# Cross attention of a decoder layer: reading the turned residual sum before its norm, and loading each weight on its own semaphore

## The chip, the cores and the metric

The kernel runs on one NeuronCore of a Trainium2 chip. The metric is the device time of one execution in microseconds (us). The five engines are named as in the profile: PE (TensorE: matrix products and transposes), DVE (VectorE), ACT (ScalarE), POOL (GpSimd) and SP (SyncE, which issues transfers). Each engine takes its instructions strictly in the order in which the program lists them, and engines wait for each other through semaphores.

## The reference

One decoder layer of width 128 on x of shape (4, 512, 128), so B = 4 batches of S = 512 rows, in float32. There are three blocks, each followed by a residual and a norm (post-norm):

```python
x = _layernorm(x + attn(x))      # causal self attention, 16 heads of 8, q and k normed
x = _layernorm(x + xattn(x, ctx))# cross attention, 8 heads of 64, context of 77 rows a batch, + bo
x = _layernorm(x + ffn(x))       # gated, hidden 352, fake-quantised: needs max|x| of ALL batches
# _layernorm(t) = (t - mean) / sqrt(var + 1e-5), without scale
# xattn: scores = (x Wq)(ctx Wk)^T / 8, softmax over 77, times ctx Wv, times Wo, + bo
```

The feed-forward block scales by the largest element of the whole x, so it starts only when the last batch has left the cross attention.

## The kernel before, in words

**Self attention.** A unit is four heads of one batch; 16 units make 48 steps `scores:0` to `scores:47` (three steps a unit: key tile 0, key tiles 1 and 3 together, key tile 2). In a step PE writes scores of up to 512 columns for four heads into the four-bank PSUM tile `ring` (`scores`, L978 to L992), ACT takes the exponent of all of it into `PT` (L494, or L497 for the third, shorter step of a unit), POOL sets the masked triangle to zero (`mask`, L427 and L431) and PE multiplies by the values (`av`, L994 to L1005). `ring` has one copy: PE can't write the scores of step n + 1 before ACT has read those of step n, so between two steps PE does other work.

**Everything else is that other work.** `qkv` (products of the turned input `xT` with `w_qkv`), `qk_stats` and `qk_norm` (norm of q and k: DVE, POOL for the power -1/2, DVE), `qkT` (turn them, copied by ACT and DVE to `qkf`), `spread` (one head per 32-row strip: by POOL, for the first q by ACT), `bound` and `guard` (a check on the size of the scores, with a branch on a loaded value), `o_copy`, `o_turn`, `o_full` (the heads' outputs gathered, normed and turned into `o_full`).

**From self to cross attention, per batch n.** `w_out` (L1081): four products of `o_full` with `w_out_sb`, rows on the partitions; `residual1` (L714) adds x on DVE, takes the four tiles' means and variances; POOL takes the power (L456, `rstd1`); `norm1` (L823): DVE norms the four tiles of `X`; `x1T` (L1089): PE turns them by four transposes; ACT copies them to `x1T` in `late` (L533). Then `cross` (L1096, two per tile of 128 rows): PE multiplies the turned tile by the folded matrix `A`, DVE subtracts the row maximum (`less_max`, L779), ACT takes the exponent (`cross_exp`, L540), DVE sums and inverts (`cross_sum`, L828), POOL multiplies (L457), PE turns the weights (`pT`, ACT copies), PE multiplies by the folded values (`cross_out`), DVE adds to `X` (L835). `stats2` and `norm2` close a batch.

**Preparation.** `prep:0` to `prep:3` make K of the context (wk), `prep:4` to `prep:11` fold Wq with K into `A` (copied by ACT, L512), `prep:12` to `prep:15` make V (wv), `prep:16` to `prep:23` fold V with Wo; DVE copies those into a buffer, which SP stores to DRAM and loads again in another layout (L351). `fw_quant` and `fwT` quantise and turn the feed-forward weights; `fwT:2` is the last.

**What sets the order.** One table written out by hand, `STEPS` (L223): a list of steps that every engine walks, taking from it those that it has a part in, in that order. Small products share three PSUM banks in rotation (`take`, L946): a step waits until the step that held its bank three small steps earlier has been read. Behind `o_full:3` the four banks of `ring` join the rotation.

**Loads.** SP and ACT each issue transfers in order. The five loads of the cross attention's inputs (context, wk, wq, wv, wo) are issued by ACT behind `w_qkv` and two small ones and count on one semaphore, `cw_in`; `prep:0` waits for all five (L1009).

## Time and profile before

| | us |
|---|---|
| runs shown | 297.53, 295.83, 298.0 (median 297.53) |
| the profiled execution | 297.42 |
| its span, first to last instruction | 295.7 |

| engine | busy us | share of span | instructions |
|---|---|---|---|
| PE (products) | 214.3 | 72% | 1697 |
| DVE | 187.2 | 63% | 558 |
| ACT | 142.5 | 48% | 171 |
| POOL | 103.6 | 35% | 142 |

The first score step starts at 27.75 us, the last ends near 193 us, cross attention of the last batch ends near 234 us, and the feed-forward block takes the rest. Transfers at the start: xT in four parts of 256 KB, w_qkv 192 KB, context 154 KB, wk, wq, wv and wo 256 KB each, w_out 64 KB, x in four parts of 256 KB.

How to read it: an engine's busy share over the whole span mixes stretches with different limits, so what counts is, stretch by stretch, which engine never rests and whom the others wait for. In a timeline, "[0.66 <-issue]" behind a row says how long the engine was idle just before it and what ended that. "x8" says how many instructions are merged in the row; a float32 product is two instructions.

### The profile page before, as it was taken

To read this page: it belongs to the slowest core of one execution; us is meant where nothing else is said; L and a number is where in the kernel's file an instruction comes from. 1 tells how busy PE (TensorE), PEld (TensorE's weight loads), DVE (VectorE), ACT (ScalarE), POOL (GpSimd) and SP (SyncE) were. 2 spreads that over 40 slices of the span, in tenths; PEclk is the share of its full clock that TensorE was granted. 3 is DMA by queue.
4 is the path that set the end of the run, shared out by engine and by line. 5 is a ranking of instruction groups with operands and counts; after the bars stand their busy time and mean duration, and the time that the engine had idled before them with its cause. 6 is when DMAs were issued, how large, how long until landed. Compare 5 with 4: busy or idle time off the path is not lost.

```text
span 295.7 us, 4763 instructions
## 1 busy us (share of the span) xinstructions
PE 214.3 (72%) x1697; PEld 119.9 (41%) x1697; DVE 187.2 (63%) x558; ACT 142.5 (48%) x171; POOL 103.6 (35%) x142
## 2 busy tenths in 40 slices
PE   2596999989989979999997999983666155533110
PEld 1262455444445543534663535652456011113110
DVE  1727544436888849898717347554493668878982
ACT  2064556635776745457676445830133054435432
POOL 6204522285444864245945314440033100000211
PEclk9989999999999999999999799996599655555555
DMA  6900014304000000000000000000000000000112
GB/s 183 298 2 1 2 45 121 95 25 126 13 3 0 2 3 0 2 0 2 1 2 0 2 0 2 0 2 1 0 1 2 0 0 0 0 0 1 35 37 71
DMA packets 12372, 7.99 MB, mean 27 GB/s; under 512 B 696, under 2 KB 11452, under 8 KB 12348
## 3 DMA queue, kind: packets, MB, share of 16 engines
q1 hardware_dynamic: 11096, 6.28, 7.6%
q10 hardware_dynamic: 1252, 1.40, 1.5%
q8 instruction: 14, 0.23, 0.3%
q14 instruction: 10, 0.08, 0.1%
HBM read 5.37 MB, written 2.31 MB: 26 GB/s over the span
## 4 chain that ended last, share of the span: by engine, by line
PE 42%; DVE 26%; ACT 12%; issue 10%; POOL 4%; DMA 3%; ACTq 1%; POOLq 0%; DVEq 0%
PE ring L989 11%; PE avb L1001 6%; ACT PT L494 6%; PE banks L1100 5%; PE banks L1118 4%; PE banks L957 3%; DMA wo_sb<-in_L_xattn_Wo_dram 3%; DVE X L641 3%; DVE ssum L832 2%; ACT PT L497 2%; DVE stat L635 2%; PE banks L1017 2%; PE banks L1025 2%; DVE spread_qk L891 2%; DVE hmaxs L894 2%
## 5 line engine op out<-in xcount | busy, mean ns | idle before, releaser
L494 ACT ACTIVATE PT<-ring 128x2048 f32<-128x2048 f32 x32 | 60.1, 1877 | 38.9 <-PE ring L989 38.9
L989 PE MATMUL ring<-spread_qk 32*128 32x256 f32 (+3 forms) x512 | 48.4, 470 | 6.7 <-ACT PT L494 3.8
L1001 PE MATMUL avb<-PT,v_aug 128*32 128x256 f32 (+3 forms) x512 | 41.8, 441 | 0.7 <-issue 0.7
L989 PEld LDWEIGHTS ring<-spread_qk 32*128 32x128 f32 x512 | 22.0, 184 | 28.4 <-issue 13.8
L431 POOL TENSOR_SCALAR_AFFINE_SELECT PT<-PT 128x512 f32<-128x512 f32 x32 | 20.5, 643 | 29.9 <-ACT PT L494 23.5
L427 POOL TENSOR_SCALAR_AFFINE_SELECT PT<-PT 128x512 f32<-128x512 f32 x32 | 19.9, 645 | 19.5 <-ACT PT L494 19.5
L472 POOL TENSOR_TENSOR rstd<-mv,neg_half 128x4 f32<-128x4 f32 x4 | 4.0, 1007 | 55.1 <-DVE mv L631 55.1
L497 ACT ACTIVATE PT<-ring 128x1024 f32<-128x1024 f32 x16 | 16.4, 1025 | 11.5 <-PE ring L989 11.4
L1001 PEld LDWEIGHTS avb<-PT,v_aug 128*32 128x32 f32 x512 | 12.8, 109 | 18.2 <-issue 13.2
L461 POOL TENSOR_TENSOR s<-s,srec 128x616 f32<-128x616 f32 x12 | 14.6, 1216 | 15.6 <-DVE srec L834 15.6
L1100 PE MATMUL banks<-folded,late 128*128 128x308 f32 x54 | 18.6, 453 | 1.1 <-DVE o_nat L710 0.7
L1065 PE MATMUL banks<-w_qkv_sb,xT 128*128 128x384 f32 x32 | 14.9, 587 | 5.2 <-DMA w_qkv_sb<-in_L_attn_W_qkv_dram 5.2
L1118 PE MATMUL banks<-folded,late 128*128 128x128 f32 (+1 forms) x120 | 16.0, 281 | 1.9 <-DVE X L837 1.2
L786 DVE TENSOR_REDUCE smax<-banks 128x4 f32<-128x308 f32 x27 | 12.6, 466 | 6.3 <-PE banks L1100 6.3
L1118 PEld LDWEIGHTS banks<-folded,late 128*128 128x128 f32 (+1 forms) x120 | 14.5, 191 | 5.2 <-ACT late L556 2.6
L1149 PE MATMUL ring<-folded,wgT 128*128 128x512 bf16 (+1 forms) x24 | 12.0, 627 | 5.8 <-ACT folded L563 4.5
L641 DVE TENSOR_SCALAR X<-X,mv,rstd 128x128 f32<-128x128 f32 x32 | 12.4, 450 | 6.1 <-POOL rstd L465 3.4
L1162 PE MATMUL banks<-wdT,folded 128*128 128x128 bf16 (+1 forms) x48 | 5.8, 312 | 13.6 <-DVE folded L905 13.6
L414 POOL TENSOR_SCALAR spread_qk<-qkf,k_cols,member 128x512 f32<-128x512 f32 x16 | 12.2, 769 | 9.2 <-DVE qkf L666 9.2
L837 DVE TENSOR_TENSOR X<-banks,X 128x128 f32<-128x128 f32 x14 | 3.9, 279 | 16.8 <-PE banks L1118 16.8
L570 ACT ACTIVATE PT<-ring,gscale 128x512 f32<-128x512 f32 (+1 forms) x12 | 8.2, 685 | 11.1 <-PE ring L1149 11.1
L591 ACT ACTIVATE X<-X,shift,rstd 128x128 f32<-128x128 f32 x16 | 6.6, 482 | 13.6 <-DVE shift L924 13.6
(165 smaller groups left out, 404.5 us busy)
## 6 DMA issues: line engine op xcount, KB each, us to landing
xT<-in_x_turned_dram SPq DMA_DIRECT2D x4, 256.0 KB, 6.2
X<-in_x_dram SPq DMA_DIRECT2D x4, 256.0 KB, 9.6
folded<-vo_d SPq DMA_DIRECT2D x4, 256.0 KB
out_dram<-X SPq DMA_DIRECT2D x4, 256.0 KB, 2.3
vo_d<-late SPq DMA_DIRECT2D x2, 308.0 KB
vo_d<-s SPq DMA_DIRECT2D x2, 308.0 KB
wk_sb<-in_L_xattn_Wk_dram ACTq DMA_DIRECT2D x1, 256.0 KB, 6.4
wqT<-in_wq_turned_dram ACTq DMA_DIRECT2D x1, 256.0 KB, 6.9
```

Of the source, the lines that this page charges most:

```text
L427: last = pool.affine_select(out=v, in_=v, pattern=[[0, G], [1, P]], compare_op=ALU.is_ge, fill=0.0, base=0, channel_multiplier=-1)
L431: last = pool.affine_select(out=v, in_=v, pattern=[[0, G], [1, P]], compare_op=ALU.is_ge, fill=0.0, base=0, channel_multiplier=-1)
L461: pool.tensor_tensor(pr, pr, srec[:, :].unsqueeze(2).broadcast_to([P, CH, M]), ALU.mult).then_inc(p2_ready, 1)
L494: nc.scalar.activation(PT[:, u % NPT, :, 512 * r:512 * r + 512], ring[:, :, :], ACT.Exp).then_inc(probs_ready, 1)
L497: nc.scalar.activation(PT[:, u % NPT, :, COL[2]:COL[2] + 256], ring[:, :, 0:256], ACT.Exp).then_inc(probs_ready, 1)
L641: last = v.tensor_scalar(view, view, mv[:, j, 0:1], rstd[:, j:j + 1], ALU.subtract, ALU.mult)
L786: after(v.tensor_reduce(smax[:, a, :], sc, AX.X, ALU.max))
L989: last = pe.matmul(ring[:, i, col:col + S - kt * P], km[32 * i:32 * i + 32, b % 2, j, kt * P:(kt + 1) * P], qm[32 * i:32 * i + 32, b % 2, ...
L1001: last = pe.matmul(avb[32 * i:32 * i + 32, kt * P:S], v_aug[:, b % 2, kt, v0:v0 + 2 * VW], PT[:, u % NPT, i, COL[kt]:COL[kt] + S - kt * P] ...
L1065: pe.matmul(take("qkv", n)[:, 0:3 * D], xT[:, n * P:(n + 1) * P], w_qkv_sb[:, :], start=True, stop=True).then_inc(qkv_psum, 1)
L1100: pe.matmul(take("cross", n)[:, 0:CM // 2], x1T[:, t * P:(t + 1) * P], A[:, b, a * (CM // 2):(a + 1) * (CM // 2)], start=True, stop=True). ...
L1118: last = pe.matmul(work[:, 0:D], p2T_of(n)[0:r, c, :], VO[0:r, b, c, :], start=(c == 0), stop=(c == CHUNKS - 1))
```

## The change

The diff has four parts that belong together, and a new order.

1. **Cross attention reads the sum ahead of its norm.** Since the norm subtracts a row's mean and divides by its deviation, the change subtracts from Wq (held as `wqT`, 128 x 4 x 128) its mean over the 128 inputs, on the chip (`centre`, on DVE: a sum over 512 columns to 4, a product by 1/128, a subtraction of 512 columns). The row's mean then drops out of the scores, and 1/deviation (`rstd1`, a column for each tile of 128 rows) enters as the scale of the exponent. The step `x1T` (four transposes, ACT copy) goes; `rT` comes: one product of 512 columns, w_out turned against `o_full`, and a DVE addition of the turned input `xT` in place. `norm1` stays, as X is still needed normed for the residual; it moves to just before the first `cross_out` of its batch.
2. **Loads.** wk and wv move from ACT's queue to SP's, third and fourth there; w_out and the second part of xT follow. On ACT context and wq come straight behind w_qkv. Each has its own semaphore, and each prep step waits for what it reads.
3. **Waits.** `prep:4` waits for `wq_ready` (the centring); `cross_exp` for `rstd1`; the first `less_max` for the stores of the folded values, which ACT's first `x1T` copy waited for; the first `cross_out` of a batch for `norm1`; `o_full`'s copy for the last reader, `rT`.
4. **The table** is replaced as a whole. `fwT:2` moves from the middle (after `scores:28`) behind `scores:47`.

```diff
-            qkv:0 qkv:1 qkv:2 qkv:3 qk_stats:0 prep:0 prep:1 prep:2 prep:3 prep:4 prep:5 qk_norm:0 prep:6 prep:7
-              prep:8 prep:9 prep:10 prep:11 qkT:0 qkT:1 bound_in:0 prep:12 bound:0 prep:13 qkv:4 qkv:5 spread:0
-              guard:0 mask:0
-            scores:0 qkv:6 qkv:7
...
-            scores:39 mask:38 o_turn:5 o_full:2 mask:39
-            scores:40 mask:40 w_out:2 av:36
-            scores:41 av:37 mask:41
-            scores:42 mask:42 norm1:2 av:38 x1T:2 av:39 cross_exp:8 cross:16 cross:17 av:40 av:41 cross_sum:8
...
-            scores:47 cross_out:11 mask:47 av:43 av:44 av:45 o_copy:7 av:46 stats2:2 norm2:2 av:47 o_turn:7
-              o_full:3 w_out:3 norm1:3 x1T:3 cross:24 cross:25 cross_exp:12 cross_exp:13 cross:26 cross:27
...
+            qkv:0 qkv:1 qkv:2 qkv:3 prep:0 prep:1 qk_stats:0 prep:2 prep:3 prep:4 prep:5 prep:6 prep:7 prep:8
+              qkT:0 qk_norm:0 spread:0 qkT:1 prep:9 bound_in:0 prep:10 prep:11 bound:0 qkv:4 guard:0
+            scores:0 qkv:5 prep:12 qkv:6
+            scores:1 mask:0 av:0 mask:1 qkv:7 mask:2 mask:3 mask:4
+            scores:2 qk_stats:1 prep:13
...
+            scores:12 o_turn:1 qkv:10 qkv:11 o_full:0
+            scores:13 mask:13 rT:0 w_out:0 qk_stats:2 mask:14 cross:0 mask:15
+            scores:14 cross:1 av:12 qk_norm:2
+            scores:15 av:13 cross_sum:0 mask:16 cross:2 cross:3 cross_exp:0
...
+            scores:40 o_turn:5 av:36 av:37 o_full:2
+            scores:41 rT:2 w_out:2 mask:41 mask:42
+            scores:42 cross:16 cross:17 cross_sum:8 av:38 cross:18 cross_exp:8
...
+            scores:47 cross_out:11 av:43 stats2:2 av:44 norm2:2 av:45 av:46 av:47 o_turn:7 o_copy:7 fwT:2
+              o_full:3 rT:3 w_out:3 cross:24 cross_exp:12 cross:25 cross:26 cross_exp:13 cross:27 cross_sum:12
+              cross:28 cross_exp:14 cross:29 cross_sum:13 cross:30 pT:24 cross:31 cross_exp:15 pT:25 cross_sum:14
+              pT:26 cross_sum:15 norm1:3 cross_out:12 pT:27 pT:28 pT:29 cross_out:13 pT:30 pT:31 cross_out:14
...
@@ SP
             sp.dma_start(scale_col[:, :], qk_scales).then_inc(scale_in, 16)
+            sp.dma_start(wk_sb[:, :], wk).then_inc(wk_in, 16)
+            sp.dma_start(wv_sb[:, :], wv).then_inc(wv_in, 16)
+            sp.dma_start(xT[:, S:2 * S], x_turned[:, S:2 * S]).then_inc(xT_in[1], 16)
...
@@ ACT
             act.dma_start(w_qkv_sb[:, :], w_qkv).then_inc(w_in, 16)
+            act.dma_start(ctxT[:, :], ctx_turned).then_inc(ctx_in, 16)
+            act.dma_start(wqT[:, :, :], wq_turned).then_inc(wq_in, 16)
...
-                elif kind == "x1T":
-                    act.wait_ge(x1T_psum, n + 1)
...
-                    nc.scalar.activation(x1T[:, :], bank("x1T", n), copy).then_inc(x1T_ready, 1)
                 elif kind == "cross_exp":
                     act.wait_ge(s2_ready, 2 * n + 2)
-                    nc.scalar.activation(s2_of(n), s2_of(n), ACT.Exp).then_inc(s2_exp, 1)
+                    act.wait_ge(rstd1_ready, n // T + 1)
+                    nc.scalar.activation(s2_of(n), s2_of(n), ACT.Exp, scale=rstd1[:, n:n + 1]).then_inc(s2_exp, 1)
@@ DVE
+            def centre():
+                dve.wait_ge(wq_in, 16)
+                after(v.tensor_reduce(wq_mean[:, :], wqT[:, :, :], AX.X, ALU.add))
+                after(v.tensor_scalar(wq_mean[:, :], wq_mean[:, :], 1.0 / D, None, ALU.mult))
+                v.tensor_tensor(wqT[:, :, :], wqT[:, :, :], wq_mean[:, :].unsqueeze(2).broadcast_to([P, 4, D]),
+                                ALU.subtract).then_inc(wq_ready, 1)
...
+                elif kind == "prep" and n == 4:
+                    centre()
...
+                elif kind == "rT":
+                    dve.wait_ge(rT_psum, n + 1)
+                    v.tensor_tensor(xT[:, n * S:(n + 1) * S], bank("rT", n), xT[:, n * S:(n + 1) * S],
+                                    ALU.add).then_inc(rT_ready, 1)
...
                 elif kind == "cross_out":
+                    if n % T == 0:
+                        dve.wait_ge(x1_ready, n // T + 1)
@@ PE
-                    pe.wait_ge(cw_in, 16 * 5)
+                    pe.wait_ge(ctx_in, 16)
+                    pe.wait_ge(wk_in, 16)
...
+                    if n == 4:
+                        pe.wait_ge(wq_ready, 1)
...
-                    turn(take("x1T", n), [X[:, n * T + t, :] for t in range(T)]).then_inc(x1T_psum, 1)
+                elif kind == "rT":
+                    pe.wait_ge(of_ready, n + 1)
+                    pe.wait_ge(w_out_in, 16)
+                    pe.matmul(take("rT", n), w_out_sb[:, :], o_full[:, :], start=True, stop=True).then_inc(rT_psum, 1)
...
-                    pe.wait_ge(x1T_ready, b + 1)
-                    pe.matmul(take("cross", n)[:, 0:CM // 2], x1T[:, t * P:(t + 1) * P],
+                    pe.wait_ge(rT_ready, b + 1)
+                    pe.matmul(take("cross", n)[:, 0:CM // 2], xT[:, tile * P:(tile + 1) * P],
```

## Rows read from the trace of the kernel before

**Rows 1.** Windows: stretch, us, busy (count) of five engines, granted clock, DMA share, GB/s.
```profile
0.00:5.20 5.20, 0.00 (x0) 0.01 (x1) 0.09 (x2) 0.43 (x1) 4.02 (x16) 1.00 0.49 135
5.20:7.90 2.70, 2.68 (x4) 1.51 (x5) 1.44 (x9) 1.06 (x2) 1.10 (x2) 1.00 0.98 311
27.75:197.00 169.25, 156.04 (x1437) 85.56 (x1441) 108.43 (x337) 101.18 (x100) 81.66 (x109) 0.99 0.07 20
197.00:211.00 14.00, 6.43 (x48) 4.32 (x38) 6.01 (x21) 1.79 (x3) 2.30 (x3) 0.65 0.00 1
```

**Rows 2.** Waits of PE, 27.75 to 197 us: us in total, times, longest.
```profile
PE ring L989 <- ACT PT L494: 3.8, 10, 0.6
PE banks L957 <- DVE o_nat L710: 2.9, 3, 1.7
...
PE banks L1100 <- DVE o_nat L710: 0.7, 1, 0.7
```

**Rows 3.** Timeline, 0 to 30 us: start, us, engine, line, idle before it.
```profile
5.22 5.25 PE L1065 MATMUL banks<-w_qkv_sb,xT 128*128 128x384 f32 x8 [5.22 <-DMA w_qkv_sb<-in_L_attn_W_qkv_dram]
...
12.50 1.65 POOL L448 TENSOR_TENSOR rstd<-mv,neg_half 128x8 f32<-128x8 f32 x1 [6.14 <-DVE mv L631]
...
13.62 3.98 PE L1017 MATMUL banks<-ctxT,wk_sb 128*128 128x308 f32 x8 [3.14 <-DMA wo_sb<-in_L_xattn_Wo_dram]
14.18 2.14 DVE L641 TENSOR_SCALAR qk<-qk,mv,rstd 128x128 f32<-128x128 f32 x8 [1.77 <-POOL rstd L448]
...
17.53 3.83 PE L1020 MATMUL banks<-kvT,wqT 64*128 64x308 f32 x16
...
22.61 2.56 ACT L510 ACTIVATE spread_qk<-qkf,q_cols 128x512 f32<-128x512 f32 x4
...
25.63 1.45 PE L1065 MATMUL banks<-w_qkv_sb,xT 128*128 128x384 f32 x4
...
27.75 1.14 PE L989 MATMUL ring<-spread_qk 32*128 32x512 f32 x8 [0.66 <-issue]
```

**Rows 4.** Groups by line: count, busy us, mean ns of one.
```profile
L913 DVE TENSOR_TENSOR X<-X,PT 128x512 f32<-128x512 f32 x4 | 2.8, 692 | 0.1
```

**Rows 5.** Timeline, 117 to 130 us.
```profile
123.56 0.33 PE L1041 MATMUL banks<-identb,wk_sb 128*128 128x128 bf16 x3
...
123.72 0.44 PE L1043 MATMUL banks<-wqT,ones 128*128 128x128 f32 x2
...
124.54 2.07 DVE L641 TENSOR_SCALAR X<-X,mv,rstd 128x128 f32<-128x128 f32 x4 [0.21 <-POOL rstd L456]
...
125.05 1.22 POOL L427 TENSOR_SCALAR_AFFINE_SELECT PT<-PT 128x512 f32<-128x512 f32 x2
...
126.66 0.66 PE L957 MATMUL banks<-ident,X 128*128 128x128 f32 x4 [0.28 <-DVE X L641]
```

**Rows 6.** Timeline, 194 to 242 us.
```profile
200.60 0.66 PE L957 MATMUL banks<-ident,o_nat 128*128 128x128 f32 x4 [0.92 <-DVE o_nat L710]
...
201.95 2.08 PE L1086 MATMUL banks<-w_out_sb,o_full 128*128 128x128 f32 x8 [0.69 <-ACT o_full L532]
204.06 0.69 DVE L717 TENSOR_TENSOR X<-banks,X 128x512 f32<-128x512 f32 x1 [3.51 <-PE banks L1086]
...
206.11 0.17 DVE L631 TENSOR_SCALAR mv<-mv 128x4 f32<-128x4 f32 x1
206.36 1.01 POOL L456 TENSOR_TENSOR rstd<-mv,neg_half 128x4 f32<-128x4 f32 x1 [7.33 <-DVE mv L631]
207.41 1.12 DVE L641 TENSOR_SCALAR X<-X,mv,rstd 128x128 f32<-128x128 f32 x4 [1.13 <-POOL rstd L456]
...
210.38 4.47 PE L1100 MATMUL ring<-folded,late 128*128 128x308 f32 x8 [0.69 <-ACT late L539]
...
211.81 0.48 DVE L786 TENSOR_REDUCE smax<-ring 128x4 f32<-128x308 f32 x1 [3.29 <-PE ring L1100]
...
227.93 0.29 DVE L837 TENSOR_TENSOR X<-banks,X 128x128 f32<-128x128 f32 x1 [2.14 <-PE banks L1118]
```

More of the change, by code:

```diff
@@ L232, in decoder_kernel @@
-            scores:5 mask:5 mask:6 mask:7 prep:19 mask:8 mask:9 prep:20
-            scores:6 qkT:2 av:4
-            scores:7 qkT:3 av:5 prep:21 bound_in:1
-            scores:8 o_copy:0 prep:22 mask:10
-            scores:9 av:6 o_turn:0 mask:11
-            scores:10 av:7 av:8 bound:1
-            scores:11 av:9 spread:1 av:10 mask:12 av:11 prep:23 o_turn:1 o_copy:1 qkv:8 guard:1 o_full:0
-            scores:12 w_out:0 mask:13 qkv:9 norm1:0
-            scores:13 mask:14 qkv:10 qkv:11 av:12 qk_stats:2 mask:15
@@ L249, in decoder_kernel @@
-            scores:22 cross_sum:3 pT:4 mask:22 cross_out:1 mask:23 av:20
-            scores:23 pT:5 guard:2 mask:24 av:21
-            scores:24 cross_out:2 pT:6 pT:7 fwT:1 cross_out:3
-            scores:25 stats2:0 o_copy:3 av:22 av:23 fw_quant:2
-            scores:26 mask:25 norm2:0 av:24 o_turn:3
-            scores:27 qkv:12 o_full:1 mask:26 qkv:13 w_out:1 qkv:14
-            scores:28 mask:27 norm1:1 qkv:15 fwT:2 mask:28 qk_stats:3 mask:29 av:25
-            scores:29 av:26 x1T:1 av:27 cross:8 cross:9
@@ new lines, in decoder_kernel @@
+            scores:18 norm1:0 cross_out:0 mask:18 o_turn:2 bound:2 spread:2 cross:4
+            scores:19 mask:19 guard:2 cross:5 pT:2
+            scores:20 av:18 fw_quant:0 cross_exp:2 cross_sum:2 pT:3 mask:20 mask:21
+            scores:21 cross:6 cross:7 cross_out:1 fw_quant:1
+            scores:22 cross_exp:3 cross_sum:3 pT:4 fwT:0 av:19 mask:22
+            scores:23 mask:23 mask:24 av:20 av:21 pT:5
+            scores:24 cross_out:2 fwT:1 mask:25 mask:26 pT:6 pT:7
+            scores:25 cross_out:3 stats2:0 fw_quant:2 o_copy:3 av:22 av:23
@@ new lines, in decoder_kernel @@
+            scores:26 qkv:12 norm2:0 o_turn:3
+            scores:27 av:24 av:25 mask:27 qkv:13
+            scores:28 qkv:14 o_full:1 qkv:15 mask:28 mask:29 w_out:1
+            scores:29 rT:1 qk_stats:3 mask:30 av:26
+            scores:30 cross:8 cross_exp:4 cross:9 qk_norm:3 cross_sum:4 av:27
+            scores:31 cross:10 o_copy:4 av:28 av:29 cross:11
+            scores:32 qkT:6 mask:31 qkT:7 norm1:1 cross_sum:5 cross_exp:5 bound_in:3
+            scores:33 mask:32 av:30 pT:8 pT:9 o_turn:4
@@ L287, in decoder_kernel @@
         ORDER = order()
-        SMALL = ("qkv", "qkT", "bound", "guard", "o_turn", "o_full", "w_out", "x1T", "cross", "pT",
+        SMALL = ("qkv", "qkT", "bound", "guard", "o_turn", "o_full", "w_out", "rT", "cross", "pT",
                  "cross_out", "prep", "fwT")
```

96 lines of the change are left out of this document (43 added, 53 removed).

## The prediction

> **What bounds the kernel now.** I read the windows first, to cut the span into stretches with one limit each; then the waits of PE in the longest of them; then the timelines of the two ends, instruction by instruction. Up to `scores:0` at 27.75 us [rows 3] the engines hand one chain to each other and none is full. From there to 197 us PE is busy 156.0 of 169.25 us [rows 1]: PE is the bound, and what is left to win is its 13.2 us of rest. The largest named parts of that rest are 3.8 us before scores (ACT still reads `ring`) and 2.9 + 0.7 us in which small steps wait for DVE's `o_nat` [rows 2]. From 197 to 211 us PE works only 6.4 of 14 us [rows 1]: this is the last batch's walk from self to cross attention, where nothing lies beside the chain. In it the norm is the long part: from the product with w_out at 201.95 to the first `cross` at 210.38, 8.4 us, of which DVE's sum, statistics, POOL's power, the norm, four transposes and a copy take all but the product itself [rows 6]. What follows 234 us is not touched.
>
> **The head.** `qkv:0` to `qkv:3` end at 5.22 + 5.25 = 10.47 as before [rows 3]. Then PE waited 3.1 us for the last of five loads and started `prep:0` at 13.62. Now it needs context and wk. Ahead of them and with them travel xT's first part 256, w_qkv 192, context 154 and wk 256 KB, 858 KB; counting wq and wv in full, 1370 KB. The core had moved 135 x 5.2 + 311 x 2.7 = 1540 KB by 7.9 us [rows 1], so all of this is in before 10.47, whichever queue brings it. (Were it not, `prep:0` could wait until 13.6 at most: at most 3 us given back.)
>
> `prep:0` to `prep:3` cost 3.98 us at the slow clock, which the durations show (0.50 us for 308 columns, against 3.83 / 16 = 0.24 from 17.5 us on [rows 3]: the two levels, 1.2 and 2.4 GHz. The granted clock reads 1.00 from 5.2 to 7.9 us [rows 1], where 384 columns take 0.656, twice what they should then; I go by the durations). So they end at 14.45, or 12.4 at the fast clock. Beside them DVE, free at about 12.45 (POOL's power starts at 12.50 [rows 3]), does the centring: a sum over 512 columns and a subtraction of 512 columns, each priced at the 0.69 of a 512-column DVE instruction [rows 4], a small one at 0.17 [rows 6] and three hand-offs of 0.05: `wq_ready` at 14.15. Behind it on DVE waits `qk_norm:0`, 2.14 us. It could not start before 14.18 anyway, as POOL's power ends only then [rows 3], so it is done at 16.3 with the centring as without. Behind `prep:4` on PE waits everything else of the head. Five folding steps at 0.48 (eight took 3.83) run from about 14.3 to 16.7; the two turns take 0.65 each, the price of four transposes [rows 6]. ACT's copy of q (at most 0.64, a quarter of the 2.56) runs from 17.35 to 18.0, its four spreads end at 20.55, and the last three copies of the folding, at 0.48 each, at 22.0. The check on the scores stands behind these copies, since it needs the banks that they free; POOL's spread of k runs beside ACT. With one `qkv` tile (0.72, half of the 1.45) between, and the 0.66 of the branch [rows 3], `scores:0` starts at about 22.9: **4.85 us earlier**. Not all is a gain: `qkv:5`, `prep:12` and `prep:13` slide behind it, where PE is full: 0.72 + 2 x 0.48 = **1.7 back**. Bounds of the head: if the folding runs at the slow clock too, 2.4 worse.
>
> One price has no row: the subtraction reads two SBUF operands while POOL's power (12.50 to 14.15) runs. The same form with POOL idle took 0.69 [rows 4]; DVE's norm of four tiles took 1.12 alone [rows 6] but 2.07 beside POOL's masks [rows 5]. So it lies between 0.69 and being held until POOL ends, 0.8 later. I take 0.69, the row of its own form and size, and keep the 0.8 for the range. The Trainium skill (SBUF — State Buffer, Who interferes with whom) says that DVE and GpSimd share one port pair, that a DVE instruction with two SBUF inputs competes with a GpSimd one that reads SBUF, and that the later one is fully blocked. By that rule this edit costs the 0.8, and the time would be 289.1 instead of the one below; the stretched norm agrees with a lock, but for another form.
>
> **The middle.** Out: three of four turns of `x1T` (0.66 each [rows 5]) and `fwT:2` (0.33 + 0.44 [rows 5], 0.7 with their overlap). In: three `rT`. 384 columns cost 1.45 / 4 = 0.36 an instruction [rows 3], so 512 cost 0.48, and two make 0.97: +0.9 for three. Net on the full engine: **+0.2**. ACT loses three copies, DVE gains three additions of 0.69 [rows 6]; DVE is busy 108 of 169 us and ACT 101 [rows 1], so both at nothing, as long as neither runs ahead of PE in a step: else up to 2.1 us for DVE.
>
> The rest is the new table's. `o_turn` and `o_full`, which stood side by side for batch 2 and made PE wait for DVE, now have two `av` or `qkv` steps between them in batches 0 to 2; between `rT` and `cross` stand `w_out` or a scores step. That takes away the causes of most of the 2.9 + 0.7 us. New stalls of a hand-made order can't be read from here, so of these and the 3.8 before scores I count **2.5**, a third; bounds: 6 gained (most of what [rows 2] names), 4 lost (as much again as PE now waits for ACT).
>
> **The tail.** `rT:3` starts where w_out's product did, 201.95. The clock there is at its lower level (granted 0.65 on average from 197 to 211 us [rows 1]), w_out's eight instructions taking 2.08 [rows 6], so I take 0.656 x 512 / 384 = 0.87 an instruction [rows 3], 1.75 in all, to 203.7; DVE adds (0.69) beside `w_out:3`, which ends at 205.8. `cross:24` starts then, 4.6 earlier. But on DVE `residual1` stands ahead of the first row maximum: from 204.06 to 206.28 it took 2.22 [rows 6], so the maximum starts at 208.05 instead of 211.81: **3.7 gained**. The wait that is added on ACT, for `rstd1`, ends at 208.05 + 0.25 + 1.0 = 209.3, ahead of the second half's subtraction at 210.1; nothing but the chain is queued behind it. `norm1:3`, 1.12 [rows 6], moves behind the last sum on DVE, where the last product's addition waited 2.14 for PE [rows 6]: hidden. `fwT:2` fits PE's rest of 0.92 before `o_full:3` [rows 6]: nothing, 0.7 if not. At the full clock (1.75 falls to 0.97, 2.08 to 1.04) up to 1.8 more.
>
> **The sum**, against the profiled execution's 297.42: -4.85 + 1.7 + 0.2 - 2.5 - 3.7 = -9.15, so **288.3 us** (what lies around the span, 1.7, is left as it is). That execution stands 0.1 below the median of the three.
>
> **Rivals.**
> *The new order rests as much or more* (0.16). PE is full in the middle; a table that loses 0 to 4 us there gives 290.8 to 294.8. For it: the 3.8 us before scores are ten waits of at most 0.6 [rows 2], so much of the rest is spread thin, and a new order has its own. Against: the `o_nat` waits are taken apart.
> *More than counted* (0.14): all named rest goes (6 us instead of 2.5) and the clock in the tail stays full for lack of the long rest (1.8 more): 288.3 - 3.5 - 1.8 = 283.0.
> *Slower: DVE's backlog blocks the banks* (0.06). `cross` now follows on `rT` with one product between, but the row maximum that frees its bank stands on DVE behind `residual1` and the statistics: 2.22 us, and two more instructions of 0.48 [rows 6], 3.2 in all. PE blocks at the third small step after it. If it waits that out in each of three batches, and the table wins nothing, the time is 290.8 + 9.6 = 300.4. It decides where PE comes back to the bank sooner than DVE gets there. For it: in the tail DVE is the later one, as above. Against: in batches 0 to 2 two scores steps (1.14 each [rows 3]), two `av` of as many columns and a `cross` lie between, some 5 us.
> *The loads don't come sooner* (within the forecast's own range): 3 us, by the bound above.
>
> The forecast, 284 to 292 with its own bounds, has 0.64. For a range that leaves out 2 in 10: from 283.5 to 294. A change of under 1%, 3 us, can't be told from none: faster by more than that needs less than 294.5. All of the forecast, of the rival above it nearly all but the top, and the larger gain: 0.87; within: 0.09; slower: 0.04.
>
> **What would show it.** `prep:0` right behind `qkv:3`, with no rest; the subtraction of `centre` at 0.69 or stretched; `scores:0` near 22.9; PE's rest from there to 197 near 10 us, with the `o_nat` waits gone; no PE waits on `less_max` around `cross`; from `rT:3` to the first maximum 6.1 us instead of the 9.9 from w_out before. Wrong would be: folding steps at 1.0 us instead of 0.48, PE rest of over 14 us in the middle, or a wait of `cross_exp` for POOL.

## The result, and the profile after

The changed kernel takes **279.43 us** (median of 10 runs, 278.80 to 280.16) against 297.0 for the kernel before on the same chip (295.04 to 298.0): a ratio of 0.9415 [0.9393, 0.9437]. The forecast was 288.3, from 283.5 to 294.0. The direction was right, the size was not: 18 us instead of 9, beyond the range and beyond the rival that hoped for more (283.0).

The profiled execution took 279.14 us, its span 277.4. I cut both spans at the same four events: the first score step, the end of the last `av`, the first row maximum of the last batch's cross attention, and the last maximum ahead of the feed-forward block.

| stretch | before | after | change | forecast |
|---|---|---|---|---|
| head: start to `scores:0` | 27.75 | 24.05 | -3.70 | -4.85 |
| middle: to the end of the last `av` | 170.56 | 160.70 | **-9.86** | -0.6 |
| walk: to the first row maximum | 13.50 | 7.81 | -5.69 | -3.7 |
| to the end of cross attention | 22.30 | 23.25 | +0.95 | 0 |
| feed-forward | 61.59 | 61.59 | 0 | 0 |
| sum | 295.7 | 277.4 | -18.3 | -9.15 |

(The middle's forecast is 1.7 + 0.2 - 2.5.) The windows of the kernel before, then of the one after; columns as in [rows 1]:

```profile
27.75:198.31 170.56, 157.35 (x1457) 86.04 (x1457) 109.03 (x340) 101.18 (x100) 82.33 (x109) 0.99 0.07 20
198.31:211.81 13.50, 5.93 (x24) 4.41 (x24) 5.40 (x19) 1.79 (x3) 1.63 (x2) 0.61 0.00 1
211.81:234.11 22.30, 12.80 (x74) 9.97 (x73) 15.41 (x45) 5.70 (x12) 5.87 (x5) 0.88 0.00 1
```

```profile
24.05:184.75 160.70, 156.35 (x1452) 85.47 (x1452) 106.54 (x345) 100.69 (x97) 81.51 (x109) 0.99 0.07 21
184.75:192.56 7.81, 5.93 (x32) 4.38 (x33) 5.47 (x20) 1.19 (x2) 0.62 (x1) 1.00 0.00 0
192.56:215.81 23.25, 13.04 (x69) 10.78 (x67) 17.20 (x49) 6.18 (x12) 6.88 (x6) 0.74 0.00 1
```

In the middle PE is busy 157.35 us before and 156.35 after. Its **rest**, length less busy, falls from 13.21 to 4.35 us: 8.9 of the 9.9 us. In the walk PE is busy for 5.93 us in both, but in the second it runs 32 instructions in that time instead of 24, at a granted clock of 1.00 instead of 0.61. Behind it the clock is lower than before, 0.74 against 0.88, and 0.95 us goes back.

A second profile of the changed kernel (e12_after_again, span 278.1) shows how far these rows repeat. The rest in the middle is 4.36 there and the walk 7.82, so both repeat. The head is 23.21, the middle 162.75 with PE busy for 158.39, and the end of cross attention 22.68: these rows move by 0.6 to 2 us from one execution to the next, with the clock (`qkv:0` to `qkv:3` took 4.21 us there and 5.46 here). A difference of that size in one of them, between two profiles, shows nothing by itself.

What is left of the waits of PE in the middle (us in total, times, longest), to be read against [rows 2]:

```profile
PE ring L1001 <- ACT PT L494: 0.9, 2, 0.8
PE ring L1001 <- ACT PT L497: 0.7, 2, 0.5
PE banks L1120 <- DVE X L849: 0.6, 1, 0.6
PE banks L1105 <- ACT o_full L533: 0.6, 1, 0.6
```

The waits for `o_nat` (3.6 before) are gone. Those for ACT's exponent were 3.8, and 2.2 more for the short step, which [rows 2] leaves out:

```profile
PE ring L989 <- ACT PT L497: 2.2, 7, 0.6
```

They are down to 0.9 and 0.7, so the two kinds together give 8.0 of the 8.9 us. None is on `less_max`: the rival of DVE's backlog did not come.

The head after, against [rows 3] (start, us, engine, line):

```profile
6.43 5.46 PE L1084 MATMUL banks<-w_qkv_sb,xT 128*128 128x384 f32 x8 [6.43 <-POOL v_aug L408]
...
11.68 2.62 PE L1036 MATMUL banks<-ctxT,wk_sb 128*128 128x308 f32 x8
...
13.91 1.65 POOL L450 TENSOR_TENSOR rstd<-mv,neg_half 128x8 f32<-128x8 f32 x1 [7.56 <-DVE mv L627]
...
14.65 0.69 DVE L723 TENSOR_TENSOR wqT<-wqT,wq_mean 128x512 f32<-128x512 f32 x1
...
15.40 2.46 PE L1039 MATMUL banks<-kvT,wqT 64*128 64x308 f32 x10 [1.10 <-DVE wqT L723]
15.60 2.14 DVE L637 TENSOR_SCALAR qk<-qk,mv,rstd 128x128 f32<-128x128 f32 x8 [0.25 <-POOL rstd L450]
...
24.05 2.09 PE L1001 MATMUL ring<-spread_qk 32*128 32x512 f32 x8 [0.20 <-issue]
```

`prep:0` follows on `qkv:3` without rest, and the centring's subtraction takes 0.69. But `qkv:0` starts at 6.43, not 5.22. The walk, against [rows 6]:

```profile
185.96 0.33 PE L1060 MATMUL banks<-identb,wk_sb 128*128 128x128 bf16 x3
...
187.04 0.66 PE L969 MATMUL banks<-ident,o_nat 128*128 128x128 f32 x4 [0.48 <-DVE o_nat L706]
...
188.38 1.13 PE L1111 MATMUL banks<-o_full,w_out_sb 128*128 128x512 f32 x2 [0.69 <-ACT o_full L533]
...
189.34 1.05 PE L1105 MATMUL banks<-w_out_sb,o_full 128*128 128x128 f32 x8
...
192.56 0.48 DVE L790 TENSOR_REDUCE smax<-ring 128x4 f32<-128x308 f32 x1
...
202.77 2.50 PE L1138 MATMUL banks<-folded,PT 128*128 128x128 f32 x10 [0.41 <-ACT PT L552]
```

From the start of `rT:3` to the first maximum there are 4.18 us (forecast 6.1), as product and w_out run at full clock: 1.05 for w_out's eight instructions, which took 2.08 before. `fwT:2` (L1060) sits in the time in which PE waits for `o_nat`, 0.48 of rest instead of 0.92. Behind the walk the first product with the folded values, L1138 (`cross_out:12`), pays the slow clock instead: 2.50, where the same ten instructions took 1.28 to 1.38 in the middle.

### The profile page after: what moved, and what is told of

It reads as the page before. It is cut to its first block, busy times and chain, and to the rows that moved or that the text cites. A ratio compares the mean times of both kernels' runs of the same rounds, so it can differ in the third digit from the quotient of the medians.

```text
span 277.4 us, 4765 instructions
## 1 busy us (share of the span) xinstructions
PE 211.3 (76%) x1689; PEld 118.6 (43%) x1689; DVE 186.4 (67%) x565; ACT 141.8 (51%) x167; POOL 102.8 (37%) x142
## 4 chain that ended last, share of the span: by engine, by line
PE 52%; DVE 21%; issue 10%; POOL 8%; ACT 7%; POOLq 0%; ACTq 0%; DVEq 0%
PE ring L1001 13%; PE avb L1013 10%; PE banks L1084 5%; PE banks L1138 5%; PE banks L1120 4%; PE banks L969 4%; PE banks L1044 2%; DVE spread_qk L903 2%; DVE hmaxs L906 2%; POOL s L463 2%; DVE X L637 2%; DVE smax L790 2%; PE banks L1111 2%; DVE ssum L842 1%; PE banks L1105 1%
## 5 line engine op out<-in xcount | busy, mean ns | idle before, releaser
L1001 PE MATMUL ring<-spread_qk 32*128 32x256 f32 (+3 forms) x512 | 49.0, 474 | 2.6 <-ACT PT L494 0.9
L1013 PE MATMUL avb<-PT,v_aug 128*32 128x256 f32 (+3 forms) x512 | 40.4, 438 | 0.0
L433 POOL TENSOR_SCALAR_AFFINE_SELECT PT<-PT 128x512 f32<-128x512 f32 x32 | 20.3, 643 | 25.8 <-ACT PT L494 19.4
L429 POOL TENSOR_SCALAR_AFFINE_SELECT PT<-PT 128x512 f32<-128x512 f32 x32 | 19.5, 634 | 19.5 <-ACT PT L494 19.5
L1084 PE MATMUL banks<-w_qkv_sb,xT 128*128 128x384 f32 x32 | 16.1, 620 | 6.5 <-POOL v_aug L408 6.4
L1120 PE MATMUL banks<-folded,xT 128*128 128x308 f32 x54 | 18.6, 453 | 0.7 <-DVE X L849 0.6
L1138 PEld LDWEIGHTS banks<-folded,late 128*128 128x128 f32 (+1 forms) x120 | 14.5, 191 | 4.0 <-ACT late L552 2.8
L1138 PE MATMUL banks<-folded,late 128*128 128x128 f32 (+1 forms) x120 | 16.1, 281 | 0.1
L637 DVE TENSOR_SCALAR X<-X,mv,rstd 128x128 f32<-128x128 f32 x32 | 10.9, 405 | 3.4 <-POOL rstd L467 3.4
```

Source lines behind the costliest of these rows:

```text
L429: last = pool.affine_select(out=v, in_=v, pattern=[[0, G], [1, P]], compare_op=ALU.is_ge, fill=0.0, base=0, channel_multiplier=-1)
L433: last = pool.affine_select(out=v, in_=v, pattern=[[0, G], [1, P]], compare_op=ALU.is_ge, fill=0.0, base=0, channel_multiplier=-1)
L637: last = v.tensor_scalar(view, view, mv[:, j, 0:1], rstd[:, j:j + 1], ALU.subtract, ALU.mult)
L1001: last = pe.matmul(ring[:, i, col:col + S - kt * P], km[32 * i:32 * i + 32, b % 2, j, kt * P:(kt + 1) * P], qm[32 * i:32 * i + 32, b % 2, ...
L1013: last = pe.matmul(avb[32 * i:32 * i + 32, kt * P:S], v_aug[:, b % 2, kt, v0:v0 + 2 * VW], PT[:, u % NPT, i, COL[kt]:COL[kt] + S - kt * P] ...
L1084: pe.matmul(take("qkv", n)[:, 0:3 * D], xT[:, n * P:(n + 1) * P], w_qkv_sb[:, :], start=True, stop=True).then_inc(qkv_psum, 1)
```

## The experiments

The question is what made the middle's rest go. Four readings: A, the new path (no norm between w_out and `cross`) and the new order each take away waits, and the gains add; B, the order alone did it; C, the path alone did it; D, neither does alone, since the old path does not allow the new order. Then, what a wait costs in all; and what the head and the end are worth.

### Path and order, one without the other

**e2_old_table**: the new path and loads, walked in the order of before, with `rT` where `x1T` stood.

```diff
-            scores:13 mask:13 rT:0 w_out:0 qk_stats:2 mask:14 cross:0 mask:15
-            scores:14 cross:1 av:12 qk_norm:2
+            scores:12 w_out:0 mask:13 qkv:9 norm1:0
+            scores:13 mask:14 qkv:10 qkv:11 av:12 qk_stats:2 mask:15
+            scores:14 rT:0
...
```

> The changed kernel (new path, new loads, centring) walked in the order of the kernel before, with rT standing where x1T stood and nothing else moved. Theory order (the middle's 9.9 us come from the new table): PE's rest between scores:0 and the end of the last av stays near 13 us as before, and the time is 292 to 296. Theory path (they come from taking the norm out of the chain between self and cross attention): rest of 6 us or less, time 284 to 288.

Measured: 294.19 us, ratio 0.9939 [0.9893, 0.9985]. The middle is 171.57 long with 14.04 of rest. Its waits of PE:

```profile
PE ring L1003 <- ACT PT L496: 3.9, 10, 0.6
PE banks L971 <- DVE o_nat L708: 2.9, 3, 1.7
PE ring L1003 <- ACT PT L499: 1.8, 7, 0.5
PE banks L1122 <- DVE xT L836: 1.7, 2, 1.1
```

These are the waits of before, with 1.7 for the new addition in x1T's place. **The path alone wins nothing in the middle.** It does shorten the walk, to 11.38.

**e3_old_path**: the path and loads of before in the new order; `norm1` stands behind w_out, `x1T` and the first `cross` one step later than `rT` and `cross` do.

```diff
-            scores:13 mask:13 rT:0 w_out:0 qk_stats:2 mask:14 cross:0 mask:15
-            scores:14 cross:1 av:12 qk_norm:2
-            scores:15 av:13 cross_sum:0 mask:16 cross:2 cross:3 cross_exp:0
+            scores:13 mask:13 w_out:0 qk_stats:2 norm1:0 mask:14 mask:15
+            scores:14 av:12 qk_norm:2 x1T:0
+            scores:15 cross:0 cross:1 av:13 cross_exp:0 cross_sum:0 mask:16 cross:2
...
```

> The kernel before (norm first, x1T turned, old loads) walked in the order of the new table; only norm1 stands right behind w_out, x1T one score step later, and the first cross steps of batches 0 to 2 behind it, one step later. Theory order: PE's rest in the middle falls to 7 us or less, time 286 to 290 (tail still 13.5 us from the last av to the first row maximum). Theory path: rest of 11 us or more, time 293 to 297.

Measured: 294.34 us (291.22 to 299.02), ratio 0.9954 [0.9910, 0.9998]; the profile is of the execution of 291.22. Rest in the middle: 12.78.

```profile
PE banks L955 <- DVE X L639: 5.3, 3, 2.6
PE ring L987 <- ACT PT L492: 1.8, 4, 0.9
PE ring L987 <- ACT PT L495: 1.6, 3, 0.7
PE banks L1098 <- ACT late L537: 1.4, 2, 0.7
```

`o_nat` is gone here too, and ACT's exponent is down from 6.0 to 3.4. In their place PE waits 5.3 for the norm (`X`) and 1.4 for the copy behind it (`late`). **The order alone wins no rest either: what it frees, the norm takes.** (This profile's middle is 2.9 us shorter than before, but 2.5 of that is PE's busy time, in the fastest of ten executions.)

**e11_old_path_later** gives that norm one more step of time (the lines taken away are those of e3_old_path).

```diff
-            scores:14 av:12 qk_norm:2 x1T:0
-            scores:15 cross:0 cross:1 av:13 cross_exp:0 cross_sum:0 mask:16 cross:2
+            scores:14 av:12 qk_norm:2
+            scores:15 av:13 x1T:0 mask:16
+            scores:16 cross:0 cross:1 av:14 av:15 qkT:4 mask:17 cross_exp:0 cross_sum:0
...
```

> As e3 (the kernel before in the new table, norm first, old loads), but with x1T and all first cross steps of batches 0 to 2 one further score step later, so that the norm has time. If the norm's chain needs only room in the table: PE's rest in the middle falls from 12.8 to 7.5 us or less, time 286 to 290. If room for it costs elsewhere (cross attention of a batch starts later and piles up behind the last scores): rest or the walk behind the last av grows, time 292 to 296.

Measured: 298.18 us, ratio 1.0037 [0.9983, 1.0091]; rest 12.94.

```profile
PE banks L955 <- DVE s L789: 2.1, 1, 2.1
...
PE banks L955 <- POOL s L459: 1.8, 2, 1.1
PE banks L1072 <- ACT late L549: 1.7, 1, 1.7
...
PE banks L955 <- DVE X L639: 1.4, 2, 0.7
```

The norm's wait falls from 5.3 to 1.4, and the steps that were pushed back (`cross` and its softmax) come due in a heap: `s` on POOL and DVE, `late`. The sum of rest stays. So, us of PE's rest in the middle:

| | path of before | new path |
|---|---|---|
| order of before | 13.21 | 14.04 |
| new order | 12.78 and 12.94 | **4.35** |

(Which way the loads are issued does not matter here: 4.39 in e1_old_loads, 13.34 in e4_loads_alone.) A, B and C fall; D stands: alone -0.4 and +0.8, together -8.9. The length of the middle says the same: 170.56 before, 171.57 with the new path alone, 167.63 and 172.41 with the new order alone, 160.70 and 162.75 with both. What is not shown is that no order at all would suit the old path; two placements were tried, by hand.

### Putting the dependency back, and moving o_full by hand

**e5_rT_waits_norm**: the changed kernel, with w_out ahead of `rT`, and `rT` made to wait for the power of the norm, which it doesn't need.

```diff
-            scores:13 mask:13 rT:0 w_out:0 qk_stats:2 mask:14 cross:0 mask:15
+            scores:13 mask:13 w_out:0 rT:0 qk_stats:2 mask:14 cross:0 mask:15
...
+                    pe.wait_ge(rstd1_ready, n + 1)
                     pe.wait_ge(w_out_in, 16)
```

> The changed kernel, same work and same table, but rT:n made to wait for rstd1 of its batch (POOL's power), as the turned tiles had to; for that w_out:n stands just ahead of rT:n. Theory path (the new order can be this tight only because nothing of the norm stands between o_full and cross): each of batches 0 to 2 makes PE wait for residual1, statistics and the power, 3.3 us less what lies between, so PE's rest in the middle grows from 4.4 to 10 to 13 us, the last batch's walk from 7.8 to 10 to 11 us, time 288 to 292. Theory order (the table alone makes the middle): rest of 6.5 us or less, time 282 to 285 through the last batch alone.

Measured: 301.8 us, ratio 1.0155 [1.0116, 1.0194], well above what I had put down. The waits themselves came as meant, three of up to 3.45 us and 9.9 in all: rest 15.76, 11.4 more, where I had expected 6 to 9 more. But PE is also busy 164.20 instead of 156.35 us, 7.8 more for the same products. Timeline of PE at the third, and windows behind the first and third:

```profile
172.66 2.05 PE L1112 MATMUL banks<-o_full,w_out_sb 128*128 128x512 f32 x2 [3.45 <-issue]
174.63 2.09 PE L1001 MATMUL ring<-spread_qk 32*128 32x512 f32 x8
```

```profile
74.00:78.00 4.00, 4.00 (x16) 1.35 (x19) 1.70 (x6) 1.02 (x1) 2.28 (x2) 0.50 0.00 0
...
172.60:180.00 7.40, 7.34 (x24) 2.65 (x24) 2.50 (x5) 1.88 (x1) 1.19 (x2) 0.57 0.00 0
```

The score step of 8 instructions takes 2.09; at full clock it took 1.14 [rows 3]. Granted clock: 0.50 and 0.57. **A rest of some 3.3 us in a full stretch cost its length, and 2.6 us more** (7.8 / 3) in slow products. My expectation had most of the first and nothing of the second.

**e10_side_by_side**: the changed kernel with `o_full:2` directly behind `o_turn:5`, without the two `av` between.

```diff
-            scores:40 o_turn:5 av:36 av:37 o_full:2
+            scores:40 o_turn:5 o_full:2 av:36 av:37
```

> The changed kernel with one step moved: o_full:2 directly behind o_turn:5, as in the order before, instead of behind two av steps. Prices that piece of the order: if such neighbours cost what the trace of before showed, PE rests 1.2 to 1.8 us more and, if the clock falls with it as after the waits of e5, works slower for some us: time 280.5 to 282.5. If the two av steps only moved the wait elsewhere: 279.4 plus or minus 0.4.

> The changed kernel itself, beside the other three on the same chip: 279.4 by all theories. For the comparison with e9 and e10, and to see how far scores:0, PE's rest and the last batch's walk differ between two profiled executions of the same program.

Measured in one call: 284.08 us, ratio 0.9577 [0.9540, 0.9615]; the changed kernel again 279.2, 0.9430 [0.9404, 0.9456]. One step moved costs 4.9 us in the medians, 4.3 between the two profiled executions (of which 0.95 is a later `scores:0`). PE there, then the like product in the changed kernel:

```profile
156.17 0.66 PE L969 MATMUL banks<-ident,o_nat 128*128 128x128 f32 x4 [1.64 <-DVE o_nat L706]
156.76 3.62 PE L1013 MATMUL avb<-PT,v_aug 128*32 128x512 f32 x24
```

```profile
148.34 2.36 PE L1013 MATMUL avb<-PT,v_aug 128*32 128x512 f32 x32
```

The wait is the one of [rows 2], 1.6 us. Behind it 24 instructions take 3.62 (0.15 each), where 32 take 2.36 (0.07); in e12_after_again the same 24 take 1.93. The middle is 3.31 us longer than there: 1.61 rest, 1.70 busy, and those 24 instructions are all of the busy part (3.62 - 1.93 = 1.69). The kernel before has the same pattern at its third batch:

```profile
162.47 0.66 PE L957 MATMUL banks<-ident,o_nat 128*128 128x128 f32 x4 [1.73 <-DVE o_nat L710]
...
164.46 2.08 PE L1086 MATMUL banks<-w_out_sb,o_full 128*128 128x128 f32 x8
```

**e13_one_step** and **e14_three_steps**: the kernel before, with `o_full` taken away from `o_turn` in batch 2, and in batches 0 to 2.

```diff
-            scores:39 mask:38 o_turn:5 o_full:2 mask:39
-            scores:40 mask:40 w_out:2 av:36
-            scores:41 av:37 mask:41
+            scores:39 mask:38 o_turn:5 mask:39
+            scores:40 av:36 o_full:2 mask:40
+            scores:41 w_out:2 av:37 mask:41
```

> The kernel before, old path and loads, with one step of its order moved: in batch 2 o_full:2 stands behind the next scores step and av:36 instead of directly behind o_turn:5 (w_out:2 one step later with it). Face value theory (a rest of PE costs what it lasts): the 1.7 us wait goes, the kernel before gets 1.5 to 2 us faster, about 295. Clock theory (the rest also drops the granted clock, 0.50 from 164.5 to 167 us, and costs about as much again): 3 to 4 us faster, 292.5 to 294. If the wait only moves: within 0.7 us of the kernel before.

> As e13, and o_full put apart from o_turn in batches 0 and 1 too (one scores step, one qkv step between). The waits for o_nat in the middle, 3.6 us in all, should go. Face value: 3 to 3.6 us faster than the kernel before, 293 to 294. Clock theory: only batch 2's wait was long enough to drop the clock, so 5 us: 291 to 292.5.

Measured: 298.63 us, ratio 1.0068 [1.0028, 1.0108], and 305.45, ratio 1.0275 [1.0179, 1.0372]. Both expectations of a gain fell: 0.7% and 2.7% slower, not faster; of what I had put down for e13_one_step, "if the wait only moves" comes nearest. (The profiled execution of e13_one_step stands 1.7 us above its median, that of e14_three_steps 4.2 below; only their waits are read.) PE's rest in the middle is 15.35 and 18.83 us, against 13.21. Waits of PE, e13_one_step, then e14_three_steps:

```profile
PE ring L989 <- ACT PT L494: 5.7, 12, 1.5
PE banks L957 <- DVE X L641: 2.8, 2, 2.5
```

```profile
PE banks L957 <- DVE X L641: 6.2, 3, 2.7
PE ring L989 <- ACT PT L494: 5.4, 11, 1.5
```

The long `o_nat` wait is gone, as meant. In its place PE waits 2.8, and 6.2, for the norm `X` (0.3 before), and more for the exponent (5.7 and 5.4, before 3.8). In the old path `o_turn`, `o_nat`, `o_full`, w_out, sum, statistics, power, norm, `x1T` and `cross` are one chain with a place in the order for each; moved back at its head, it is late at its foot. That is the reason for D, as far as these orders show it: **wherever `o_full` was moved back with the norm in the chain (e3, e11, e13, e14), the rest that it freed came back behind it.** An old path with all of its later steps set anew by hand was not run.

### The head

**e1_old_loads**: the changed kernel with the transfers issued as before, `prep:0` waiting for all five. **e4_loads_alone**: the kernel before with only the new issue and semaphores.

```diff
-                    pe.wait_ge(ctx_in, 16)
-                    pe.wait_ge(wk_in, 16)
+                    for loaded in (ctx_in, wk_in, wq_in, wv_in, wo_in):
+                        pe.wait_ge(loaded, 16)
```

> The changed kernel with the loads issued as in the kernel before (wk and wv back on ACT's queue, the two small ones ahead of the context) and prep:0 waiting for all five; path and table stay the new ones. If the own semaphores carry the head: qkv:0 starts again near 5.2 us instead of 6.4, prep:0 near 13.6 instead of 11.7, scores:0 near 26 instead of 24.05, and the time is 281 to 282 against 279.4. If they carry nothing (the centring or the norm of q and k sets the head's end): scores:0 within 0.5 us of 24.05 and 279.4. The middle's rest on PE stays near 4.4 us by both.

> The kernel before with nothing changed but the loads: issued as in the changed kernel, each on its own semaphore, prep steps waiting for what they read. If PE's wait of 3.1 us for the last load set the head: prep:0 near 11.7 us instead of 13.6, scores:0 near 26, time 295 to 296 (about 1.8 less than 297.0). If it was hidden behind the norm of q and k: scores:0 at 27 or later, within 0.7 us of the kernel before.

Measured: e1_old_loads 282.62 us, 0.9554 [0.9513, 0.9595], 3.2 above the changed kernel; e4_loads_alone 293.77, 0.9917 [0.9876, 0.9958], 2.8 below the kernel before in the same call (296.6). So **the new issue and the semaphores together are worth about 3 us**, in either kernel. PE in e1_old_loads:

```profile
14.14 4.00 PE L1035 MATMUL banks<-ctxT,wk_sb 128*128 128x308 f32 x8 [3.45 <-DMA wo_sb<-in_L_xattn_Wo_dram]
```

3.45 us of rest, for the last load. No run separates the two parts, but rows of the kernel before suggest that the semaphores would have done it alone: there the context, issued at 2.08, landed after 5.4 us, and wk, issued at 2.49, after 6.4, so both were in by 8.9, ahead of 10.47. And the new issue has a price. In e1_old_loads `qkv:0` starts at 5.22, in e4_loads_alone at 6.43 as in the changed kernel. The transfer of w_qkv, KB and us from issue to landing, before and after:

```profile
w_qkv_sb<-in_L_attn_W_qkv_dram ACTq DMA_DIRECT2D x1, 192.0 KB, 4.3
```

```profile
w_qkv_sb<-in_L_attn_W_qkv_dram ACTq DMA_DIRECT2D x1, 192.0 KB, 5.5
```

It is issued at 0.80 in both; what is issued right behind it has changed, and it lands 1.2 us later. (The first line is e1_old_loads's too, the second e4_loads_alone's. The profile names POOL's `v_aug` as what ended the wait at 6.43; its memset ended at 6.35, but in the kernel before it ended at 6.36, and `qkv:0` had been running since 5.22. In e12_after_again the same wait, to 6.30, is put down to w_qkv's transfer.)

**e8_small_first**: the two small loads go back ahead of the context on ACT.

```diff
             act.dma_start(w_qkv_sb[:, :], w_qkv).then_inc(w_in, 16)
-            act.dma_start(ctxT[:, :], ctx_turned).then_inc(ctx_in, 16)
-            act.dma_start(wqT[:, :, :], wq_turned).then_inc(wq_in, 16)
...
+            act.dma_start(ctxT[:, :], ctx_turned).then_inc(ctx_in, 16)
+            act.dma_start(wqT[:, :, :], wq_turned).then_inc(wq_in, 16)
```

> The changed kernel with the two small loads of ACT's queue back between w_qkv and the context, where they stood before, all else the same. If the context's and wq's bytes right behind w_qkv are what made qkv:0 start at 6.43 instead of 5.22 us: qkv:0 at 5.2 to 5.6, scores:0 0.8 to 1.2 us sooner, time 278.2 to 278.7. If wk on SP's queue behind xT is: qkv:0 stays at 6.3 to 6.5 and the time at 279.4.

Measured: 278.64 us, 0.9376 [0.9345, 0.9407]. `qkv:0` starts at 5.65 and `scores:0` at 22.55, 1.5 us earlier than in the changed kernel's first profile; yet the middle is 2.1 us longer (162.82), all of it busy time. The stretch from 24 to 28 us in the changed kernel, and in e8_small_first:

```profile
24.00:28.00 4.00, 3.95 (x14) 1.60 (x14) 1.89 (x9) 1.81 (x1) 0.00 (x0) 0.74 0.03 6
```

```profile
24.00:28.00 4.00, 4.00 (x10) 1.85 (x6) 1.50 (x5) 1.88 (x1) 0.64 (x1) 0.50 0.02 4
```

The scores begin earlier, at a lower granted clock. But that is not this edit's doing: the changed kernel's second profile, without it, has `scores:0` at 23.21, a middle of 162.75 and a granted clock of 0.50 from 24 to 28 us. Beside that one the edit brings `scores:0` 0.7 us forward and leaves the middle as it is. In the medians it gains 0.6 to 0.8, with intervals that overlap.

**e7_no_centre** leaves the centring's arithmetic out, so that the row's mean stays in the scores and the results are not those of the layer; only its time is read.

```diff
-                after(v.tensor_reduce(wq_mean[:, :], wqT[:, :, :], AX.X, ALU.add))
...
+                v.memset(wq_mean[:, :], 0.0).then_inc(wq_ready, 1)
```

> The changed kernel without the centring of Wq (its sum, product and subtraction left out, a small memset in their place; the row's mean then stays in the scores). If the norm of q and k ends the head's chain anyway: scores:0 within 0.3 us of 24.05, time 279.0 to 279.6. If the centring is on the path: prep:4 about 1.1 us sooner and all behind it, time 278.0 to 278.5.

Measured: 279.81 us, 0.9453 [0.9392, 0.9515]: no gain. The centring is hidden, as the norm of q and k on DVE and POOL's power set the end beside it: the folding starts at 13.47, without rest, but then PE waits 1.10 us for the norm and turns q and k from 17.03, where the second profile of the changed kernel has 16.96.

### The end

**e6_fwT_middle** puts `fwT:2` back into the middle.

```diff
-            scores:28 qkv:14 o_full:1 qkv:15 mask:28 mask:29 w_out:1
+            scores:28 qkv:14 o_full:1 qkv:15 fwT:2 mask:28 mask:29 w_out:1
```

> The changed kernel with fwT:2 back in the middle (behind qkv:15 after scores:28) instead of PE's rest before o_full:3. If fwT:2 is what keeps PE's clock at the upper level there (granted 1.00 against 0.61 before): rT:3 and w_out:3 take about twice as long, the walk from the last av to the first row maximum 9.5 us instead of 7.8, and with 0.7 us more in the middle the time is 281 to 282. If the shorter walk by itself keeps the clock: walk 7.8 us, time 279.5 to 280.3.

Measured: 279.94 us (277.96 to 281.95), 0.9415 [0.9346, 0.9484]: no difference in time that could be told. In the profile the walk is 9.18 instead of 7.81, at a granted clock of 0.81:

```profile
187.28 0.66 PE L969 MATMUL banks<-ident,o_nat 128*128 128x128 f32 x4 [0.93 <-DVE o_nat L706]
188.62 2.08 PE L1111 MATMUL banks<-o_full,w_out_sb 128*128 128x512 f32 x2 [0.69 <-ACT o_full L533]
```

With `fwT:2` elsewhere the rest before `o_full` is 0.93 again, and `rT:3` takes 2.08 instead of 1.13. The walk's 1.4 us are there in one profile. Its middle, where PE now has `fwT:2` to do, is 161.51, between the two profiles of the changed kernel, and the times spread over 4 us, so what `fwT:2` is worth stays open.

**e9_reordered_end** has e8_small_first's loads and the last batch's steps in another order (`norm1:3` and the first `cross_out` ahead of later transposes).

```diff
-              cross:28 cross_exp:14 cross:29 cross_sum:13 cross:30 pT:24 cross:31 cross_exp:15 pT:25 cross_sum:14
-              pT:26 cross_sum:15 norm1:3 cross_out:12 pT:27 pT:28 pT:29 cross_out:13 pT:30 pT:31 cross_out:14
+              cross:28 cross_exp:14 cross:29 cross_sum:13 cross:30 pT:24 pT:25 cross:31 cross_exp:15 cross_sum:14
+              norm1:3 cross_out:12 pT:26 pT:27 cross_sum:15 cross_out:13 pT:28 pT:29 pT:30 pT:31 cross_out:14
```

> The changed kernel with two edits: the two small loads ahead of the context on ACT's queue, and a new order for the last tiles (pT:25 ahead of cross:31 and of ACT's last exponent, behind which its copy stood for 1.6 us; norm1:3 where DVE waits for POOL ahead of the last sum; cross_out:12 ahead of pT:26). If that copy holds up cross_out:12 and with it the end: from the first row maximum to the end of norm2 21.8 to 22.6 us instead of 23.25, time 277 to 278.3. If POOL's chain of products alone sets the end: 23 us and more, time 278.3 to 279.

Measured: 278.31 us, 0.9406 [0.9377, 0.9435], with e12_after_again at 0.9430 [0.9404, 0.9456] beside it. The end of cross attention takes 22.64 against 22.68: the order there brought nothing, and whether the 0.9 us between the medians, which the loads may bring, are real is not settled.

## Why the prediction was wrong

**The step that failed is the middle's term for the new table**: "of these and the 3.8 before scores I count 2.5, a third; bounds: 6 gained ... 4 lost". 8.9 us of rest went, 6.4 more than counted, in both profiles; even the bound of 6 was too small, as it left out the 2.2 for the short step. And PE's busy time fell by 1.0 where I had added 1.7 + 0.2 (in the second profile it rose by 1.0). In the first profile that makes 9.26 us against the forecast. The other misses (+1.15, -1.99, +0.95) nearly cancel, by luck: 288.3 - 9.15 = 279.15.

Two mistakes are in that one term.
- *The path was priced by its instructions, the order by the waits it names.* The path got +0.2, the table a third of some waits. The 2 x 2 above shows that neither the path nor the order takes rest away alone; what the path is worth is the order that it allows. With the norm out of the chain, `cross` follows on `rT` and one addition, so o_full can be moved away from o_turn without anything being late behind it, and the small steps can be set between score steps where PE would wait for ACT.
- *A wait was priced at its length.* The row `164.46 2.08` of the kernel before, eight instructions that cost 1.05 in the changed one, stood in its trace behind the 1.73 us wait, and I did not ask what that wait cost through the clock. e10_side_by_side shows it in the new kernel: 1.6 us of rest, and 1.7 more. Of the 2.9 us of PE's work that I counted and that didn't show, 1.1 is w_out in the middle (4.4 to 3.3 us for 24 instructions). Another 1.8 is `prep:16` to `prep:23` (8.2 to 6.4 us for 64 instructions): three of these steps now stand side by side and take 2.10 together, where each took 1.09 by itself. In the second profile, where the clock is lower at the start of the scores (0.50 against 0.74 from 24 to 28 us), 2.0 of the 2.9 are spent again, on slow products.

**The head**: -3.70, not -4.85. The semaphores, the restless start of prep, the folding at full clock and the slide of `qkv:5`, `prep:12` and `prep:13` came as worked out. The step that missed is its first: "`qkv:0` to `qkv:3` end at 5.22 + 5.25 = 10.47 as before". I checked that the bytes are in by then, and not what they do to the load in front of them: 1.2 us. In the second profile `qkv:0` starts late too, at 6.30, but there the four steps take only 4.21 us, and `scores:0` comes at 23.21. Two things about the numbers: the last sum of that paragraph, 22.0 + 0.72 + 0.66, is 23.4 as it is written, and not 22.9; and the 27.75 that it is set against is not fixed, as the same order with the same loads had `scores:0` at 29.57 in e13_one_step and 25.21 in e14_three_steps.

**The lock**: [rows 3] had POOL's power at 1.65 us. After, it ran from 13.91 to 15.56, and the subtraction started beside it, at 14.65, and took 0.69, the time of its form with POOL idle. The Trainium skill (SBUF — State Buffer, Who interferes with whom) has the later of the two fully blocked; for this pair, with POOL reading 128 x 8, the trace does not agree, and 0.69 was the right choice.

**The walk**: -5.69, not -3.7. 1.8 of the 2.0 us of the miss are the clock, which the prediction had set apart ("up to 1.8 more"). It took the lower level because the walk before had it. There w_out took 2.08 [rows 6] before the long rest of 4.56 came, behind small rests of 0.72, 0.92 and 0.69. `fwT:2` halves the middle one of these, and in e6_fwT_middle, with it put elsewhere, the clock falls again. Yet these rests are not the whole cause: behind the same three, without `fwT:2` between, w_out's eight instructions took 2.07 in e4_loads_alone but 1.16 in e13_one_step, e14_three_steps and here in e2_old_table:

```profile
200.86 1.16 PE L1107 MATMUL banks<-w_out_sb,o_full 128*128 128x128 f32 x8 [0.69 <-ACT o_full L535]
```

With `fwT:2` there, the product behind `o_full:3` ran at the full clock in all ten traces; without it, in three of six. So `fwT:2` may help, what else decides stays open, and one trace could not tell which level the new walk would get.

**The end of cross attention**: 0 forecast, +0.95 measured (+0.38 in the second profile). `norm1:3` was counted as hidden and was (DVE still waits 0.82 for PE before the last addition), though it took 1.97 beside POOL instead of 1.11. The clock is what costs here (L1138 2.50): this stretch takes 23.25 at a granted clock of 0.74, 22.68 at 0.79 in the second profile and 22.44 at 0.85 in e1_old_loads; the walk's steps had been followed without asking in what state PE is left.

**The rivals**: "more than counted" had the right sign, and both of its gains came, the named rest and the full clock in the walk, the second not for the reason given: the clock before had fallen ahead of the long rest. Its 283.0 still stood 3.6 above the time, for the same term. The order did rest less, not more; the loads came sooner; DVE's backlog blocked no bank.

**Held**: no wait for `o_nat` in the middle, none on `less_max`, none of `cross_exp` for POOL (`rstd1` ready at 193.74, used at 194.49).

## What to carry to other kernels

Price a dependency that goes together with the order that it allows: a new order without the shorter chain, or the shorter chain in the old order, can each be worth nothing and both together the whole gain of a stretch. On an engine that is full, count a rest at its length and then look for slow products behind it; in e10_side_by_side that doubled its price. Let each step wait only for the loads that it reads, and look at what their bytes do to the transfer issued in front of them. And profile one program twice before reading a difference of a microsecond.
